# Storing the results of five row blocks in parts of 119 and 9 partitions

## The edit

For row blocks 0 to 4 the store becomes two transfers on the same queue, partitions 0 to 118 and partitions 119 to 127. Blocks 5, 6 and 7 keep the single transfer. The source tile, the destination and the bytes are the same. Each transfer adds 16 to dev_free, so the waits on it count transfers instead of blocks.

```diff
--- before.py
+++ after.py
@@ -349,6 +349,15 @@
             eng.dma_start(x_all[:, gs].rearrange("p g e f -> p g (e f)"),
                           x.rearrange("(g p e) f -> p g (e f)", p=P, e=HALF)[:, gs]).then_inc(x_loaded[half], 16)
 
+
+        def shares(s):
+
+            return ((0, 119), (119, P)) if s < S - 3 else ((0, P),)
+
+        def all_left(s):
+
+            return 16 * sum(len(shares(i)) for i in range(s))
+
         block = ctx.enter_context(nc.Block())
 
         @block.sync
@@ -356,7 +365,7 @@
             load_x(sp, 0)
             sp.wait_ge(last_out, 1)
             sp.dma_start(out_rows[S - 1], flat(dev)).then_inc(dev_free, 16)
-            sp.wait_ge(dev_free, 16 * S)
+            sp.wait_ge(dev_free, all_left(S))
 
             def general():
                 rows_of = [v.rearrange("(g p e) c -> g p e c", p=P, e=HALF) for v in (adj, x, out)]
@@ -555,7 +564,8 @@
 
             def rows_out(s):
                 hold(act, out_ready, s + 1)
-                act.dma_start(out_rows[bass.ds(s, 1)].rearrange("s p g w -> p (s g) w"), flat(dev)).then_inc(dev_free, 16)
+                for p0, p1 in shares(s):
+                    act.dma_start(out_rows[s, p0:p1], flat(dev)[p0:p1]).then_inc(dev_free, 16)
 
             def one(s, side, first, last):
                 for c in range(CH):
@@ -721,7 +731,7 @@
 
                         dve.wait_ge(y_ready, s)
                         if s > 1:
-                            dve.wait_ge(dev_free, (s - 1) * 16)
+                            dve.wait_ge(dev_free, all_left(s - 1))
                         pieces = spread(in_loop, block_rows(s - 1))
                     for i in range(D):
                         d = c * D + i
@@ -771,7 +781,7 @@
 
             dve.wait_ge(hsum_ready, 1)
             dve.wait_ge(ab_ready, 1)
-            dve.wait_ge(dev_free, (S - 1) * 16)
+            dve.wait_ge(dev_free, all_left(S - 1))
             dve.wait_ge(bank_out, 2 * AB)
             link(nc.vector.tensor_tensor(sums[:, 1], raw[:, 1, :, 0:F1], raw[:, 1, :, F1:GC], ALU.add))
             link(nc.vector.tensor_tensor(sums[:, 1], sums[:, 1], ab[:, 1, (S - 1) * T:S * T].to_broadcast([P, T, F1]), ALU.mult))
```

## The program it belongs to

```python
def gnn(x, adj, W, a):
    h = x @ W
    f1, f2 = h @ a[:64, 0], h @ a[64:, 0]
    e = leaky_relu(f1[:, None] + f2[None, :], 0.01)
    e = where(adj > 0, e, -1e12)
    return elu(softmax(e, axis=1) @ h)

out = layernorm(x + gnn(x, adj, W, a))      # 8192 x 64, float32
```

## The kernel as it stood

| | |
|---|---|
| median of 3 runs | 680.96 us (680.56 to 681.49) |
| the profiled execution's own time | 680.56 us |
| its span in the profile | 678.8 us |
| TensorE matmul busy | 617.0 us (91%) |
| ScalarE busy | 570.8 us (84%) |
| VectorE busy | 545.6 us (80%) |
| GpSimd busy | 255.2 us (38%) |
| read from HBM | 270.57 MB, 402 GB/s over the span |
| results written | 2.10 MB |

### Profiler output for the unedited kernel

One profiled execution on the slowest core, in us unless ns is written; L12 is line 12 of the kernel. 1 busy time (PEld: TensorE's weight loads), 2 busy tenths in 40 slices (PEclk: granted clock), 3 DMA queues, 4 the chain that ended last, 5 costly groups with the idle time before them and its releaser, 6 DMA issues.

```text
span 678.8 us, 23333 instructions
## 1 busy us (share of the span) xinstructions
PE 617.0 (91%) x10472; PEld 611.6 (90%) x10472; DVE 545.6 (80%) x954; ACT 570.8 (84%) x597; POOL 255.2 (38%) x340
## 2 busy tenths in 40 slices
PE   5789998998989998999989998899999999999990
PEld 5689998998989998999989998899899999999990
DVE  4688776888868896788968888688887889788976
ACT  3799885999769995899949998599979999699940
POOL 4299941620251219712215102443135244521020
PEclk9899999999999999999999999999999999999996
DMA  9999999999999999999999999999999999999930
GB/s 173 108 109 109 109 109 108 109 108 109 119 109 109 108 109 119 108 109 109 110 119 108 109 109 112 115 110 109 107 117 107 108 107 108 118 107 104 102 41 18
DMA packets 52183, 72.87 MB, mean 107 GB/s; under 512 B 1904, under 2 KB 28528, under 8 KB 52080
## 3 DMA queue, kind: packets, MB, share of 16 engines
q0 software_dynamic: 47520, 67.11, 100.8%
q10 hardware_dynamic: 3248, 2.92, 1.5%
q1 hardware_dynamic: 1312, 1.31, 0.6%
HBM read 270.57 MB, written 2.10 MB: 402 GB/s over the span
## 4 chain that ended last, share of the span: by engine, by line
PE 72%; POOL 9%; DMA 8%; DVE 4%; another core or an unknown queue 3%; issue 2%; ACT 1%; ACTq 0%; DVEq 0%
PE acc L927 55%; PE turned L911 14%; DMA marks<-in_adj_dram 7%; POOL parts L270 2%; POOL parts L266 2%; POOL sums L265 2%; PE acc L864 2%; PE acc L892 1%; POOL tree L420 1%; DMA w_in<-in_L_gnn_W_dram 1%; PE acc L885 1%; POOL tree L429 1%; POOL marks L388 1%; DVE f1row L613 1%
## 5 line engine op out<-in xcount | busy, mean ns | idle before, releaser
L538 ACT ACTIVATE signs<-f1row,f2huge 128x1024 fp8e4<-128x1024 f32 x512 | 540.8, 1150 | 13.6 <-DVE edges L672 10.4
L927 PE MATMUL acc<-parts,edges 128*128 128x130 f16 x8192 | 509.4, 220 | 6.3 <-DVE edges L672 3.2
L927 PEld LDWEIGHTS acc<-parts,edges 128*128 128x128 fp8e5 x8192 | 477.1, 98 | 7.7 <-DVE f1row L613 4.3
L672 DVE TENSOR_TENSOR edges<-turned,signs 128x512 int32<-128x512 int32 x256 | 176.7, 690 | 101.6 <-PE turned L911 94.7
L911 PE MATMUL turned<-ident,marks 128*128 128x128 bf16 x2048 | 156.7, 220 | 30.6 <-DMA marks<-in_adj_dram 28.8
L699 DVE TENSOR_TENSOR seen<-turned,seen 128x512 int32<-128x512 int32 x256 | 174.3, 681 | 0.0
L678 DVE TENSOR_TENSOR edges<-turned,edges 128x512 int32<-128x512 int32 x256 | 174.2, 681 | 0.0
L388 POOL DMA_DIRECT2D marks<-in_adj_dram x90 | 68.7, 766 | 238.7 <-PE turned L911 232.2
L911 PEld LDWEIGHTS turned<-ident,marks 128*128 128x128 bf16 x2048 | 125.7, 98 | 33.9 <-issue 20.0
L503 ACT COPY raw<-acc 128x390 f32<-128x390 f32 (+1 forms) x48 | 18.4, 457 | 63.7 <-PE acc L927 62.8
L321 POOL TENSOR_TENSOR tiny<-tiny 128x8 f32<-128x8 f32 x21 | 4.2, 198 | 53.2 <-DVE tiny L316 52.1
(11 more groups left out here) (116 smaller groups left out, 194.8 us busy)
## 6 DMA issues: line engine op xcount, KB each, us to landing
marks<-in_adj_dram POOLq DMA_DIRECT2D x46, 1024.0 KB, 53.3
marks<-in_adj_dram POOLq DMA_DIRECT2D x28, 512.0 KB, 59.5
marks<-in_adj_dram POOLq DMA_DIRECT2D x16, 256.0 KB, 67.1
out_dram<-dev ACTq DMA_DIRECT2D x7, 256.0 KB, 10.2
x_all<-in_x_dram SPq DMA_DIRECT2D x1, 1024.0 KB, 5.6
x_all<-in_x_dram ACTq DMA_DIRECT2D x1, 1024.0 KB, 6.9
out_dram<-dev SPq DMA_DIRECT2D x1, 256.0 KB, 2.6
w_in<-in_L_gnn_W_dram ACTq DMA_DIRECT2D x2, 16.0 KB, 4.7
```

The lines of the kernel that those rows point to most:

```text
L538: nc.scalar.activation(signs8[:, d % 4, :, c], f1row[:, side], ACT.Relu, bias=f2huge[:, 2 * d + c:2 * d + c + 1], scale=HUGE, saturate=Fal ...
L672: nc.vector.tensor_tensor(pos32[:, d % 4], turned32[:, d % 2], signs32[:, d % 4], ALU.bitwise_and) \
L927: last = nc.tensor.matmul(at(kind, k), made[:, d % 4, P * k:P * k + P, c], parts[:, t, kind], start=(d == 0 and c == 0 and k == k0), stop= ...
```

## Expected

It took the slowest DMA engine's loads and stores to set TensorE's waits. The sum lay between -4 us (laggards relieved) and +5 us (all level); it took -2.5 us, giving 678.5 us, range 674.8 to 684.5.

## On the chip

Run time went up by 0.64%.

The changed kernel takes 685.18 us (median of 4 runs, 684.86 to 685.85) against 680.77 us before (4 runs, 680.56 to 681.49): 4.4 us more, a ratio of 1.0064 with a 95% interval of 1.0047 to 1.0082. The profiled execution took 685.85 us, with a span of 684.0 us.

The account below looks back on a forecast made before the run.

Parts of the forecast that it names:

- The bound: At TensorE's waits for adjacency loads: a load completes only with its slowest engine, whose whole work, stores included, sets the wait.
- The shares: In each changed store: 119 partitions on seven engines, 9 on nine; an engine in both takes 36 packets.
- The unit price of 50 ns: In the stores' queue: 50 ns a packet, so a store costs an engine 0.8 us, five cost 4 us.
- The step that failed: At the DMA engines: the lagging ones are among those relieved of stores and lag by over 9 us; likelier than not.
- the chance of 0.50 for faster: For the whole kernel: probability 0.50 that the time falls by over 0.2%.
- The rival named in the prediction: At the DMA engines: all level, the seven loaded become slowest, 684.5 us; slower by over 0.2% was given 0.25.
- The sum's own +5 us: At the seven loaded engines: 1.0 us more a store, 5 us over five, if all engines are level.
- the range's lower end of 674.8 us: For the whole kernel: the fastest time that the forecast range allowed, 674.8 us.
- the sum's -4 us: At engines in neither part: rid of five stores' 4 us, a gain if the laggards are among them.
- The sum's -2.5 us: For the whole kernel: the net gain taken, part of it eaten by TensorE, full from 510 us on.
- The second issue on ScalarE: On ScalarE, at each of the five changed stores: one more issue, some 0.4 us five times.
- the later landing of the store: At the store's source tile: it holds nobody, since the tile is written again a row block later.

## Afterwards

### Why the prediction was wrong

The main cause of the slower time: the parts of 119 and 9 partitions put 36 packets of 1 KB a store on seven DMA engines, where the whole store puts 16 on each of sixteen, and one of the seven was already within about 1 us of being the last engine of all. TensorE waits for a load of the adjacency matrix until its last engine is done: before the change the last packet ended at 654.2 us, and the wait at 654.4 us. Twenty packets more in five stores are 5.0 us more work on that engine at the prediction's 50 ns apiece (5.9 us at the 59 ns that the traces show), and the last load landed 5.2 us later in the profile (659.6 instead of 654.4 us); the time grew by 4.4 us. With five even stores in two parts of 64 the kernel took 680.65 us, as before the change. With 114 and 14 partitions, which load six engines with 40 packets, it took 5.3 us more than before, and a single engine was at work in the last 6 us of the loads; with 115 and 13, which load only five engines but with 48, it took 1.6 us more. So the engine that costs is the one that the 114 load and the 115 don't, called the sixth below.

Point by point:

- The bound was right. The prediction had the loads' slowest engine, its stores included, set the time. With the first five stores left out the kernel took 676.29 us, 4.9 us less, where the prediction had 4 us for five stores on an engine.
- The shares were right, seven engines with 36 packets a store, and the packet counts of the queue fit them in every variant. The unit price of 50 ns was about right: five whole stores cost 61 ns a packet (4.9 us for 80), and the sixth engine with 40 packets instead of 36 cost 5.3 us instead of 4.4 us, 47 ns for each of the twenty more.
- The step that failed: "the lag ... need be only 1.4% of 640 us, which I take as likelier than not", that is, that the lagging engines are among the nine relieved ones by a margin over 9 us. Engines do lag, eight of them 7 to 11 us behind the other eight, but the laggards are on both sides. With the nine relieved and the seven at their old 16 packets, the kernel took 680.07 us: the relief alone was worth 0.6 to 1.2 us. The margin was about 1 us, not 9. No row that the prediction used showed an engine by itself, and the chance of 0.50 for faster rested on none. But the trace of before could have told: in windows of 1 us its DMA share is 0.61 of 1.24 at 647 us and still 0.58 at 652 us, so eight of the sixteen engines are late together. For the full gain all seven loaded engines had to be among the eight early ones. Had nothing else been known, that had a chance of under 0.1% (an estimate: 8 of the 11440 ways to choose seven of sixteen).
- The rival named in the prediction, the seven loaded engines as the slowest, is what happened, though with level engines as its reason. They aren't level: five of the seven have 6.4 to 7.8 us of slack (32 packets more in each of five stores, at 50 to 59 ns, cost 1.6 us), and only two are late. It ended at 685.18 us, above the range's top of 684.5 us. The sum's own +5 us on 680.96 us is 686.0 us; taking 1.5 us off it for the range had no row behind it, and that is why the time fell outside. Nor had the range's lower end of 674.8 us: the sum's -4 us gives 677.0 us.
- The sum's -2.5 us supposed a gain partly eaten by a full TensorE. It was a delay that came through undiminished: from 510 us on TensorE kept the pace of before and never made it up.
- The second issue on ScalarE and the later landing of the store were rightly set to nothing: two even transfers cost nothing that could be measured, and in the changed kernel's profile no engine waits for a store to land.

What stays open is why these eight engines lag. The queue that brings the instructions moved 84 packets, 1.38 MB, in 0.7% of 16 engines' time, some 76 us. If eight engines carry it, that is 9.5 us on each (an estimate), and eight engines are 7 to 11 us behind the others. One of them does carry some: in the trace of 114 and 14 partitions the last engine, alone at work, starts a load packet every 0.08 us, pauses from 657.7 us while one instruction packet takes 0.9 us, and goes on. That the early engines carry none isn't shown. That the five engines which the 115 load are among the six of the 114 isn't either; the four runs fit one set of slacks (6.4 us for the first five, 0.6 us for the sixth, at 50 ns a packet), and no run loaded the sixth alone.

### What to carry to other kernels

When DMA engines are nearly full, count a transfer's work per engine and not in sum: the bytes, the packets and the share of the queue stayed the same here while the time grew by 4.4 us. A partition count that 16 divides kept the shares even here; moving work off some engines pays only if all the laggards are among them, and a run with the relief alone tells that before the burden is added. How many engines come last can be read before any change: the DMA share in windows of 1 us at the end of the last load, over the share when all are at work, here 0.61 of 1.24 for eight of sixteen. A price that a sum gives for a rival should bound the range in full.

### What was not expected of the hardware

- With one store in parts of 113 and 15 partitions, all the packets of the 113 on one engine, the issue of the second part held ScalarE for 56.5 us instead of 0.4 us, and the kernel took 716.76 us. A single transfer of 61 partitions, with 122 packets on one engine, held nobody. An issue on an engine's own queue isn't always free for that engine; what held it isn't shown.
- The DMA engines of one kernel differ by 7 to 11 us in 640 us, in two groups of eight: the DMA share falls from 1.24 to 0.61 within 5 us and then stays near 0.6 until about 2 us before the end. With 115 and 13 partitions 32 packets more a store on each of five engines cost 1.6 us, and 106 packets more on one engine cost nothing.
- A store beside full loads lasts as long as its fullest engine: with 16, 34 and 46 packets on one engine 6.0, 12.8 and 17.2 us, some 375 ns for each packet of 59 ns, about one load packet of 324 ns between two of the store's.
